# Causal masks added by VectorE as it takes the maxima, and attention's first step moved into token mixing

### Which function is being tuned?

```python
def token_mixing(x, ...):                       # 16 images, L=256 tokens, D=256
    ew = jnp.exp(w_bias * local_mask)
    ek = jnp.exp(k)
    num = jnp.einsum('ts,nsd->ntd', ew, ek * v)
    den = jnp.einsum('ts,nsd->ntd', ew, ek)
    h = (jax.nn.sigmoid(q) * num / den) @ out_w + out_b + _flatten(x)
    return layernorm(h) * ln_g + ln_b

def attention(x, ...):                          # 16 heads of 16, S = 256 + 32 text tokens
    scores = jnp.einsum('bhqd,bhkd->bhqk', q, k) / math.sqrt(hd)
    causal = jnp.tril(jnp.ones((s, s), dtype=bool))
    scores = jnp.where(causal[None, None], scores, jnp.asarray(-10000.0, scores.dtype))
    probs = jax.nn.softmax(scores, axis=-1)
    return jnp.einsum('bhqk,bhkd->bhqd', probs, v) @ Wo + bo   # heads merged

h = token_mixing(x)
h = jnp.concatenate([h, txt], axis=1)
h = h + attention(layernorm(h))
h = h + feed_forward(layernorm(h))              # butterfly stages, GELU, hidden 1024
return h
```

### Which lines change?

The mask products on TensorE are gone, and each head's scores start their own accumulation. VectorE takes the maxima with an instruction that adds a bfloat16 mask, negates, writes the scores back and gives the minimum, one instruction for each head (text rows: one for each group of four). Batch 0's turning, projections and splits, and batch 1's statistics and normalisation, are issued in token mixing's steps BATCH + 2 and BATCH + 3 instead of in attention's steps 0 and 1; the text rows' turned tiles come out through another pair of banks for that. The rows of ones in `k_st` are written by DMAs instead of GpSimd. Some tiles are allocated in another order, so that batch 0's parts do not overlay mixing's memory.

```diff
             if turn.is_step(BATCH + 2):
+                k.attend_first["normalise"](act)
                 act.wait_ge(k.xn_txt_ps, 1)
-                act.activation(k.xt_txt[0][:], k.psum[:, KVB:KVB + 2], ACT.Copy).then_inc(k.xt_txt_hi, 1)
-
-            if turn.is_step(BATCH + 3):
-                k.attend_first["normalise"](act)
-            if turn.is_step(BATCH + 4):
-                k.attend_first["round_xt"](act)
+                act.activation(k.xt_txt[0][:], k.psum[:, TXTB:TXTB + 2], ACT.Copy).then_inc(k.xt_txt_hi, 1)
+
...
+            if turn.is_step(BATCH + 2):
+                k.attend_first["round_xt"](act)
+                for x in range(2):
+                    k.attend_first["leave_high"](act, x)
             if b := turn.batch(3):
                 act.wait_ge(k.y_ready, b.n + 1)
                 wait_since(act, s["out_ps"], b.n)
                 act.activation(y_hi[:], y[:], ACT.Copy).then_inc(s["y_hi_ready"], 1)
+            if turn.is_step(BATCH + 3):
+                k.attend_second["normalise"](act)
...
-            if turn.is_step(BATCH + 3):
-                dve.wait_ge(k.xt_txt_hi, 1)
-                dve.tensor_tensor(k.xt_txt[1][:], k.psum[:, KVB:KVB + 2], k.xt_txt[0][:].bitcast(F32),
-                                  ALU.subtract).then_inc(k.xt_txt_lo, 1)
             if turn.is_step(BATCH):
                 k.attend_first["stats"](dve)
-            if turn.is_step(BATCH + 4):
+            if turn.is_step(BATCH + 2):
+                dve.wait_ge(k.xt_txt_hi, 1)
+                dve.tensor_tensor(k.xt_txt[1][:], k.psum[:, TXTB:TXTB + 2], k.xt_txt[0][:].bitcast(F32),
+                                  ALU.subtract).then_inc(k.xt_txt_lo, 1)
+                k.attend_second["stats"](dve)
+                residual(turn.batch(4))
                 k.attend_first["rest_xt"](dve)
+                quotient(turn.batch(3))
+                return
+            if turn.is_step(BATCH + 3):
+                k.attend_first["split"](dve)
...
             if turn.is_step(BATCH + 1):
                 pe.wait_ge(k.xn_txt_ready, 1)
-                pe.wait_ge(k.ekv_ready, BATCH)
+                pe.wait_ge(k.y_ready, BATCH - 1)
                 for c in range(2):
                     for i in range(4):
-                        last = pe.transpose(k.psum[:, KVB + c, P * i:P * i + P], xn_txt[:, i, P * c:P * c + P], k.ident[:])
+                        last = pe.transpose(k.psum[:, TXTB + c, P * i:P * i + P], xn_txt[:, i, P * c:P * c + P], k.ident[:])
                 last.then_inc(k.xn_txt_ps, 1)
+            if turn.is_step(BATCH + 2):
+                pe.wait_ge(k.ekv_ready, BATCH)
+                pe.wait_ge(k.eq_ready, BATCH)
+                k.attend_first["turn_xn"](pe)
+                for x in range(2):
+                    k.attend_first["project_qk"](pe, x)
...
             if turn.is_step(BATCH + 1):
                 k.attend_first["moments"](pool)
+            if turn.is_step(BATCH + 2):
+                pool.wait_ge(k.xt_txt_lo, 1)
+                k.attend_first["put_txt"](pool)
+                k.attend_second["put_txt"](pool)
+                k.attend_second["moments"](pool)
...
+            if turn.is_step(BATCH + 2):
+                moments1(turn.batch(4))
...
+    def leave_high(act, b, x):
+
+        act.wait_ge(s[("q_ps", "k_ps")[x]], b.n + 1)
+        if x == 0:
+            if starts(b):
+                act.wait_ge(k.xn_txt_ps, 1)
+            else:
+                all_stacked(act, Batch(b.n - 1))
+        for a, ps in enumerate((Q_BANKS, K_BANKS)[x]):
+            last = act.activation(parts[:, 0, x, S * a:S * a + S], k.psum[:, ps, 0:S], ACT.Identity,
+                                  bias=k.b_qk[:, x, a:a + 1])
+        last.then_inc(s["part_h"], 1)
+
...
+    def turn_xn(pe, b):
+        pe.wait_ge(s["xn_ready"], b.n + 1)
+        if starts(b):
+            pe.wait_ge(k.xt_txt_lo, 1)
+        if b.n == 1:
+            pe.wait_ge(s["rest_h"], 1)
+        wait_since(pe, s["m1_max"], (b.n - 1) * GROUPS)
+        for a in range(2):
+            for t in range(2):
+                last = pe.transpose(k.psum[:, a, P * t:P * t + P], xn[:, t, P * a:P * a + P], k.ident[:])
+        last.then_inc(s["xnT_ps"], 1)
+
...
+        def spread_ones(stack):
+
+            sp.dma_start(stack[SR:SR + NPARTS], ones_row[:].unsqueeze(1).broadcast_to([NPARTS, NH, S])).then_inc(s["ones_in"], 16)
 
         def step(turn):
             if b := turn.batch(3):
@@ -882,6 +982,13 @@
                              ).then_inc(s["v_rep_in"], 16)
             if b := turn.batch(1):
                 u = b.stack
+                if starts(b):
+                    sp.wait_ge(k.xn_txt_ps, 1)
+                if b.n == 1:
+                    guard_mix(sp)
+                    sp.wait_ge(s["ones_set"], 1)
+                    for i in range(STACKS):
+                        spread_ones(k_st[i])
...
+        def negated_max(dve, out, scores, mask):
+
+            return dve.tensor_tensor_reduce(scores, scores, mask, -1.0, KEEP, ALU.add, ALU.min, out)
+
         def maxima(b, g):
             if g == 0:
                 wait_since(dve, s["mp_ready"], b.n)
             dve.wait_ge(s["m0_ps"], b.n * GROUPS + (g + 1))
-            dve.tensor_reduce(nmax[:, 0, 4 * g:4 * g + 4], k.psum[:, 0].rearrange("p (h c) -> p h c", h=4), AX_X, ALU.max,
-                              negate=True).then_inc(s["m0_max"], 1)
+            for j in range(4):
+                last = negated_max(dve, nmax[:, 0, 4 * g + j:4 * g + j + 1], k.psum[:, 0, P * j:P * j + P], k.mask_q[:, 0:P])
+            last.then_inc(s["m0_max"], 1)
             dve.wait_ge(s["m1_ps"], b.n * GROUPS + (g + 1))
-            dve.tensor_reduce(nmax[:, 1, 4 * g:4 * g + 4], k.psum[:, 1:3].rearrange("p t (h c) -> p (t h) c", h=2),
-                              AX_X, ALU.max, negate=True).then_inc(s["m1_max"], 1)
+            for j in range(4):
+                last = negated_max(dve, nmax[:, 1, 4 * g + j:4 * g + j + 1],
+                                   k.psum[:, 1 + j // 2, L * (j % 2):L * (j % 2) + L], mask_m1[:])
+            last.then_inc(s["m1_max"], 1)
             dve.wait_ge(s["mt_ps"], b.n * GROUPS + (g + 1))
             if g == 0:
                 wait_since(dve, s["txt_spread"], b.n)
-            dve.tensor_reduce(nmax_txt[:, g:g + 1], k.psum[:, 3, 0:S], AX_X, ALU.max,
-                              negate=True).then_inc(s["mt_max"], 1)
+            negated_max(dve, nmax_txt[:, g:g + 1], k.psum[:, 3, 0:S], mask_mt[:]).then_inc(s["mt_max"], 1)
 
...
                     pe.wait_ge(s["rest_h"], 2 * min(b.n + 2, BATCH))
                 wait_since(pe, s["m0_max"], b.n * GROUPS + g)
-                pe.matmul(bank(0), k.ident_bf[:], k.mask_q[:], start=True, stop=False, skip_group_check=True)
                 for j, h in enumerate(heads):
-                    last = pe.matmul(k.psum[:, 0, P * j:P * j + P], q[0:SR, h, 0:P], kk[0:SR, h, 0:P], start=False,
-                                     stop=True, skip_group_check=True)
+                    last = pe.matmul(k.psum[:, 0, P * j:P * j + P], q[0:SR, h, 0:P], kk[0:SR, h, 0:P], start=True, stop=True)
                 last.then_inc(s["m0_ps"], 1)
             elif which == 1:
 
                 wait_since(pe, s["m1_max"], b.n * GROUPS + g)
                 for c in range(2):
-                    pe.matmul(k.psum[:, 1 + c].rearrange("p (h c) -> p h c", h=2)[:, :, P:L], k.ident_bf[:],
-                              k.mask_q[:, 0:L].rearrange("p (h c) -> p h c", h=2), start=True, stop=False,
-                              skip_group_check=True)
                     for j in range(2):
                         h = heads[2 * c + j]
-                        last = pe.matmul(k.psum[:, 1 + c, L * j:L * j + L], q[0:SR, h, P:L], kk[0:SR, h, 0:L], start=False,
-                                         stop=True, skip_group_check=True)
+                        last = pe.matmul(k.psum[:, 1 + c, L * j:L * j + L], q[0:SR, h, P:L], kk[0:SR, h, 0:L], start=True,
+                                         stop=True)
                 last.then_inc(s["m1_ps"], 1)
             else:
 
                 if g == 0:
                     wait_since(pe, k.h_done, b.n - 1)
                 wait_since(pe, s["mt_max"], b.n * GROUPS + g)
-                pe.matmul(k.psum[:, 3, L:S], k.ident_bf[:], k.mask_txt[:], start=True, stop=False, skip_group_check=True)
                 for j, h in enumerate(heads):
-                    last = pe.matmul(k.psum[LT * j:LT * j + LT, 3, 0:S], q[0:SR, h, L:S], kk[0:SR, h, 0:S], start=False,
-                                     stop=True, skip_group_check=True)
+                    last = pe.matmul(k.psum[LT * j:LT * j + LT, 3, 0:S], q[0:SR, h, L:S], kk[0:SR, h, 0:S], start=True,
+                                     stop=True)
                 last.then_inc(s["mt_ps"], 1)
 
...
+            if own_b and not starts(own_b):
+                turn_xn(pe, own_b)
+            if turn.is_step(2):
```

(188 more changed lines are left out.)

46 lines of the change are left out of this document (27 added, 19 removed).

### What did one profiled run look like?

The page is one execution under the profiler, slowest core; times in us unless marked ns, Lnnn a source line. Parts: engine busy times, 40 slices in busy tenths (PEclk is TensorE's granted clock), DMA queues, the critical chain, the costliest instruction groups (busy, mean ns, idle before and its releaser), DMA issues.

```text
span 858.9 us, 17554 instructions
## 1 busy us (share of the span) xinstructions
PE 761.4 (89%) x6698; PEld 615.4 (72%) x6744; DVE 588.1 (68%) x1131; ACT 385.7 (45%) x763; POOL 365.9 (43%) x620
## 2 busy tenths in 40 slices
PE   3489999935799999999999999989789999999994
PEld 2379888835577777777777777766478988888894
DVE  6948888952867777777777777775256565565642
ACT  5724354332165555565655555644443233333330
POOL 3457999984264443444443433433422102222200
PEclk9689999967699999999999999999799999999998
DMA  7322222103333332222333323120000000000000
GB/s 252 125 62 62 69 67 62 38 1 113 84 92 91 87 88 79 70 62 76 91 91 91 86 78 83 50 75 7 3 1 25 26 26 1 26 25 26 25 25 25
DMA packets 49267, 52.91 MB, mean 62 GB/s; under 512 B 6040, under 2 KB 46752, under 8 KB 49184
## 3 DMA queue, kind: packets, MB, share of 16 engines
q1 hardware_dynamic: 49184, 51.79, 20.7%
HBM read 17.78 MB, written 5.24 MB: 27 GB/s over the span
## 4 chain that ended last, share of the span: by engine, by line
PE 62%; POOL 13%; DVE 13%; issue 7%; ACT 3%; DMA 1%; DVEq 0%; SPq 0%; POOLq 0%; ACTq 0%
PE psum L109 12%; PE psum L111 11%; PE psum L110 11%; PE psum L1276 5%; PE psum L1266 4%; PE psum L1265 3%; PE psum L1230 3%; PE psum L1218 2%; POOL y_lo L716 2%; POOL zg L707 2%; PE psum L1225 2%; POOL xtb L703 2%; PE psum L1280 2%; DVE ff_g_hi L1511 2%; PE psum L1240 2%
## 5 line engine op out<-in xcount | busy, mean ns | idle before, releaser
L1366 POOL TENSOR_SCALAR_AFFINE_SELECT prob<-prob 128x256 f32<-128x256 f32 x256 | 110.2, 440 | 79.1 <-ACT prob L925 75.2
L925 ACT ACTIVATE prob<-psum 128x448 f32<-128x448 f32 x256 | 118.6, 550 | 30.5 <-PE psum L1266 29.8
L1044 DVE TENSOR_REDUCE nmax<-psum 128x4 f32<-128x1024 f32 x64 | 78.4, 1224 | 47.7 <-PE psum L1230 47.7
L1485 ACT ACTIVATE ff_g<-psum,b_gelu 128x512 f32<-128x512 f32 x72 | 49.5, 688 | 130.4 <-PE psum L111 129.3
L1511 DVE TENSOR_SCALAR ff_g_hi<-ff_g 128x512 fp32r<-128x512 f32 x72 | 44.3, 615 | 79.1 <-ACT ff_g L1485 79.1
L109 PE MATMUL psum<-w_dn_hi,ff_g_hi 128*128 128x256 f32 x288 | 81.5, 283 | 8.3 <-DVE ff_g_lo L1513 8.3
L110 PE MATMUL psum<-w_dn_lo,ff_g_hi 128*128 128x256 f32 x288 | 80.4, 279 | 0.0
L111 PE MATMUL psum<-w_dn_hi,ff_g_lo 128*128 128x256 f32 x288 | 80.2, 279 | 0.0
L1451 POOL TENSOR_SCALAR ff_ve<-ff_mv 128x4 f32<-128x4 f32 x9 | 2.5, 279 | 151.0 <-DVE ff_mv L1417 150.9
L1266 PE MATMUL psum<-q_st,k_st 99*128 99x288 bf16 x256 | 66.0, 292 | 0.0
L831 POOL TENSOR_SCALAR xt_hi<-xt_txt_hi 128x64 fp32r<-128x64 f32 x16 | 10.0, 627 | 130.8 <-PE psum L111 130.6
(11 more groups left out here) (225 smaller groups left out, 2216.5 us busy)
## 6 DMA issues: line engine op xcount, KB each, us to landing
q_st<-parts SPq DMA_DIRECT2D x96, 144.0 KB, 2.9
k_st<-parts SPq DMA_DIRECT2D x96, 144.0 KB, 2.6
x_raw<-in_x SPq DMA_DIRECT2D x16, 256.0 KB, 2.7
xt_raw<-in_xt SPq DMA_DIRECT2D x16, 256.0 KB, 2.8
out_h<-ff_out SPq DMA_DIRECT2D x16, 256.0 KB, 2.5
v_rep<-v_txt_dram SPq DMA_DIRECT2D x16, 128.0 KB
fold_up<-in_w_exp SPq DMA_DIRECT2D x1, 1028.0 KB, 10.3
fold_dn<-in_w_con SPq DMA_DIRECT2D x1, 1024.0 KB, 5.7
```

The lines of the kernel that those rows point to most:

```text
L925: act.activation(prob[:, i % HSLOTS], k.psum[:, SCORE_BANKS[i % 3], 0:W_KT1 + S], ACT.Exp).then_inc(s["exp_done"], 1)
L1044: dve.tensor_reduce(nmax[:, 1, 4 * g:4 * g + 4], k.psum[:, 1:3].rearrange("p t (h c) -> p (t h) c", h=2), AX_X, ALU.max, negate=True).then ...
L1366: pool.affine_select(out=v, in_=v, compare_op=ALU.is_ge, fill=0.0, base=0, pattern=[[0, 2], [1, P]], channel_multiplier=-1).then_inc(s["se ...
L1485: act.activation(g[:, c % 2], k.psum[:, UB[c % 2]], ACT.Gelu, bias=k.b_gelu[:, c:c + 1]).then_inc(s["g_ready"], 1)
```

### What were the times without the change?

| what | before |
|---|---|
| time, median of 3 (lowest, highest) | 859.71 us (858.41, 859.85) |
| the profiled execution's own time | 860.61 us |
| its span | 858.9 us |
| TensorE busy over the span | 761.4 us (89%) |
| VectorE busy over the span | 588.1 us (68%) |
| TensorE / VectorE busy in 320 to 340 us | 19.57 / 14.91 us of 20 |
| starts of xt_lo in three steps running | 258.41, 282.68, 306.92 us (24.3 us a step) |
| granted TensorE clock, 205 to 215 us | 0.50 |
| granted TensorE clock, 300 to 560 us | 1.00 |

### What did the forecast say?

The prediction took TensorE to bound attention's steady steps, busy 19.6 of every 20 us. From 859.7 us it subtracted 15 us for the masks and 7 us for the handoff, giving 838 us, range 816 to 872.

### Faster or slower?

The kernel now needs 2.5% less time.

| what | before | after |
|---|---|---|
| time, median of 4 (lowest, highest) | 859.78 us (858.41, 860.33) | 837.83 us (837.15, 839.61) |
| ratio to before, 95% interval | | 0.975 (0.9731 to 0.9769) |
| span of the profiled execution | 858.9 us | 836.2 us |
| TensorE busy over the span | 761.4 us (89%) | 734.3 us (88%) |
| VectorE busy over the span | 588.1 us (68%) | 636.6 us (76%) |

Every batch passes once through `xt_lo`, so the starts of that instruction tell where the 22.7 us of the span were gained: 8.7 us by the second batch, 10.6 by the fourth, 9.3 more over the next twelve, and 2.8 behind the last. A plain step is one without the text rows' output, which comes every fourth step and adds 0.8 us.

A forecast was written before the change was run, and what follows sets the result against it.

The forecast's parts named there:

- TensorE's saving of 2.0 us a step, all of it on the path: Attention's steady steps: removing the mask products frees TensorE 2.0 us a step, all on the path while TensorE bounds.
- VectorE's pass, 1.8 to 3.6 us more a step, which takes back about 1.0 us: Maxima in attention's steps: four instructions per reduction add 1.8 to 3.6 us; longer last maxima cost about half TensorE's saving.
- 1.0 us a step for 15 steps: Attention's steps: the gain left after the longer last maxima hold TensorE, 1.0 us times 15 steps, 15 us.
- The handoff, 7 us: Mixing to attention: 17.6 us moves into mixing's last steps, mixing grows some 4 us, text projections stay; gain 7 us.
- The way to the slower side: an instruction with an unknown price, 880 us: Attention's maxima: if the new instruction costs 0.15 us more than a plain pass, VectorE bounds, 880 us; slower chance 0.22.

### Why the time was right and its two terms were not

The kernel was forecast at 838 us and took 837.83 us. The direction was right; the closeness is chance, because two mis-sized terms cancelled. The masks, moved from products on TensorE into VectorE's pass, were forecast to gain 15 us and gained 9.0 us alone. The move at the handoff from token mixing to attention was forecast to gain 7 us and gained 13.9 us alone. The main cause of the measured 22 us is thus the handoff: with the move alone the kernel took 845.43 to 846.25 us, with the masks alone 850.66 to 851.86 us, and 860.03 us with neither. The masks are the smaller part, and the two add up (22.9 us apart, 22.2 us together).

**TensorE's saving of 2.0 us a step, all of it on the path.** The size was nearly right: 2.25 us from start to start, since a mask product of the text rows holds TensorE 0.11 us and not 0.05. "All of it" was not. With the old reductions and no mask at all, a plain step fell from 24.25 to 23.08 us, 1.17 us. The rest became pauses: 0.67 us a step ahead of the transposed scores, where TensorE waits for ScalarE's exponentials (the waits of its weight loads for them rose from 0.24 to 1.08 us a step), and 0.38 us ahead of the text rows' scores, for which the profile names no releaser and which stays open. That the exponentials are a cause was tried: with each cut from 550 to 413 ns the same products cost 1.46 us a step, and the first pause grew by 0.38 us only. Both sums give 2.2 us. TensorE runs ahead of the exponentials by three banks, and each removal there brings it nearer to them. Before, TensorE was busy 19.6 of 20 us, which was taken to mean that it alone sets the pace; it hid that the next limit was so near.

**VectorE's pass, 1.8 to 3.6 us more a step, which takes back about 1.0 us.** The work was sized well: 2.93 us a group in place of 2.12 us, 3.2 us a step. What it takes back was less than forecast: 0.40 us a step, from 23.08 to 23.48 us, where TensorE waits 0.66 us for the last maxima in place of 0.2 to 0.3 us for xt_lo. The place of the wait was forecast, its size was not. The rest went into VectorE's idle time among the maxima: over the whole execution it sat idle for 47.7 us in front of the old reductions over 1024 columns, and for 0.4 us in front of the passes that replace them. With the products in place the same pass cost only 0.16 us a step.

**1.0 us a step for 15 steps.** It was 0.77 us: 24.48 us a step before and 23.71 after, mean of the twelve steps between the fourth and the last batch. The steps were not alike either. In attention's first steps there are no exponentials and no products with values beside the maxima, and there the new pass sets the pace: with the masks alone the step from the second to the third batch took 25.8 us in place of 23.5 us, and in the changed kernel it took 22.0 us where the handoff alone had 19.35 us. The clock is not the reason: with no mask and the old reductions that step took 18.9 us at a granted clock of 0.61 in 210 to 220 us, where the changed kernel had 0.62. With the masks alone the kernel was 1.9 us behind at the fourth batch, gained 9.1 us in the twelve steps and 2.8 us behind the last. The forecast gave every step the same gain, and this was missing from it.

**The handoff, 7 us.** The form of the argument was right: the second batch's turning, at 208.1 us before and at 192.1 us in the changed kernel, was held by work that could be done sooner. With the handoff moved and the old masks, that batch's xt_lo began 11.0 us earlier and the third's 15.2 us earlier, though mixing's last tile was ready at 199.05 us and not at 190.45 us, 8.6 us later (4 us had been forecast). Two things were missed. The text projections were forecast to stay, and they do stand on the way to that xt_lo, but from 192.2 us on, beside mixing's end; with most of the new first step done there too, the xt_lo that came 19.5 us behind mixing's last tile came with it. And GpSimd's fills of the rows of ones, 11.7 us in all, went too: replaced alone by DMAs in the kernel before they gave 1.9 us by the medians and 3.8 us at the last batch by the traces. The remaining 10 to 12 us were measured only together; how they divide between batch 0's projections and batch 1's statistics was not tried.

That TensorE is slow there did cost something, though it did not eat the gain. The 24 products of the text projections took 2.7 us before, at a granted clock of 1.00 in 195 to 200 us; they took 4.4 us with the handoff alone (0.83 in 190 to 200 us) and 5.1 us in the changed kernel (0.56). In the next steps the clock was as low before as after: 0.59 and 0.55 of 2.4 GHz in 220 to 230 and 230 to 240 us before, and 0.62 and 0.53 in 210 to 220 and 220 to 230 us after, so for most of these stretches at the lower of its two levels, 1.2 GHz, in both.

**The way to the slower side: an instruction with an unknown price, 880 us.** It was named, and such a condition can be read only from rows of the instruction itself; its 880 us lay beyond the range's 872. It is two instructions, 324 ns and a read of 140 ns at 128 columns, but they start 0.25 us apart. The plain reductions start 1.05 ns per column and some 75 ns apart (0.61 us for 512 columns), which would be 0.21 us for 128: the new pass costs 0.04 us more, not 0.15 us. The Trainium skill, VectorE: DVE Perf Modes, section on two Vector instructions with no wait between them, says that an operation which also writes out its accumulator is two instructions; the trace agrees, with one 140 ns read behind each pass.

### What carries over to other kernels?

Before counting an engine's removed work as gained, look at what that engine would meet if it were early: here 2.25 us of products a step gave 1.17 us, because about a third of the saving went to waits for exponentials and a sixth to another pause. Busy time alone does not show it. Size the start of a pipeline by itself, for its steps lack the work that hides a slower pass, and it may hold more than many steady steps give: 13.9 us lay in one handoff and 9.0 us in sixteen batches of lighter products. When a forecast has two terms, run each part alone, since a sum that fits proves neither.

### What did the runs show of the hardware?

A fill on GpSimd, which touches 3 partitions only, held an fp32 to bfloat16 cast of VectorE in SBUF: 3.16 us in place of 0.46 us, and the two shared no data. The hold stands inside the cast's own duration, not as idle time before it: the cast began at 215.85 us and ended at 219.01 us, 0.3 us behind the end of the last of three fills (218.69 us). The Trainium skill, SBUF — State Buffer, section on its two separate sides, has VectorE and GpSimd share a pair of ports as an exclusive lock for the whole instruction, for an instruction of VectorE in a mode that uses two ports, or with two inputs in SBUF beside one of GpSimd that reads SBUF. The trace agrees in that the cast waited for the fill's end, and with DMAs in place of the fills it is back at 0.46 us. The change makes the same kind of collision anew, with the splits it moves beside mixing's GpSimd work. VectorE and then GpSimd in the changed kernel:

```profile
188.31 1.58 DVE L935 TENSOR_TENSOR parts<-rest,parts 128x576 bf16<-128x576 f32 x1
189.81 1.53 DVE L931 CAST parts<-rest 128x576 bf16<-128x576 f32 x1
191.38 1.72 DVE L935 TENSOR_TENSOR parts<-rest,parts 128x576 bf16<-128x576 f32 x1
```

```profile
188.01 1.27 POOL L756 TENSOR_TENSOR y_lo<-y,y_hi 128x512 fp32r<-128x512 f32 x1 [5.04 <-ACT y_hi L596]
189.23 1.80 POOL L741 TENSOR_TENSOR xtb<-xt_raw,rows 128x512 f32<-128x512 f32 x1
190.99 1.50 POOL L745 TENSOR_TENSOR zg<-z,rows 128x512 f32<-128x512 f32 x1
```

VectorE's three take 0.75, 0.46 and 0.75 us elsewhere, so 2.9 us of mixing's longer end look like such holds; that is read from the trace, and no run took them away.
